# One ring of eight PSUM banks, the rope product kept in its bank, and the scores issued ahead of the values

### What does this kernel compute?

```python
xn = _layernorm(x, axis=-1)
s = _L0_attn_ref(xn, wq, wk, wv, wo)   # window of 128 keys, rope on q and k
g = _silu(_L0_ffn_ref(xn, w_gate, w_up, w_down, s_gate, s_up, s_down))
x = x + s * g
...
q = _rope(q, pos); k = _rope(k, pos)
scores = jnp.einsum('bqhgd,bshd->bhgqs', qg, k) * sm_scale
attn = jax.nn.softmax(jnp.where(allowed[None, None, None], scores, neg), axis=-1)
out = jnp.einsum('bhgqs,bshd->bqhgd', attn, v).reshape(B, S, N_Q_HEADS * HEAD_DIM)
return out @ wo
```

### What does the change do?

All eight banks become one ring, which also carries the first transposes of x, scores, transposes of P, values and output; which product gets which bank is laid down at build time from a table of estimated durations. The semaphores of those products are replaced by two for each bank, filled and freed. The scores' two banks are signalled one by one instead of together. The cosine product of the rope is written back into the chunk's bank, and the addition reads the bank and writes SBUF; the bank is freed by the addition, and the wait for the SBUF buffer moves from the product to the addition. In TensorE's order the scores of the tile after next stand in front of the values of this tile. The first part of the transposed P now signals one counter only where a second part follows. The orders of the other engines stay as they are.

```diff
-RING = (5, 6, 7)
+RING = range(8)
...
 PSUM_JOBS = ("x", "total", "w", "q", "g", "t", "d")
+TAKES = {"x0": 0.5, "x": 0.5, "total": 0.2, "w": 0.5, "q": 0.3, "g": 0.9, "t": 0.45, "d": 2.4, "v": 0.5, "p": 0.45, "pv": 1.4,
+         "wo": 2.75, "s": 0.7}
+HELD = {"x0": 4.0, "x": 2.5, "total": 1.0, "w": 2.0, "q": 1.5, "g": 2.5, "t": 1.5, "d": 4.0, "v": 2.0, "p": 2.5, "pv": 2.5,
+        "wo": 5.0, "s": 5.0}
+HALF = 1.4
 def ring_places():
+    spot, turns, back, opened, now = {}, {b: 0 for b in RING}, {b: 0.0 for b in RING}, set(), [0.0]
     def begin(key):
+        b = min((b for b in RING if b not in opened), key=back.get)
         spot[key] = (b, turns[b])
         turns[b] += 1
         opened.add(b)
+        now[0] = max(now[0], back[b])
+    def end(key, takes, held):
+        now[0] += takes
+        back[spot[key][0]] = now[0] + held
         opened.discard(spot[key][0])
     def whole(key):
         begin(key)
+        end(key, TAKES[key[0]], HELD[key[0]])
+    def piece(p, held):
         if p is not None:
+            key = ("chunk", p[1], p[3])
+            if p[4] == 0:
+                begin(key)
+                now[0] += HALF
+            else:
+                end(key, HALF, held)
+    def chunk(block, c):
+        for half in range(2):
+            piece((0, block, block, c, half), 3.0)
+    def scores(tile):
+        for b in range(2):
+            whole(("s", tile, b))
+    for t in range(TPB):
+        if t in (TPK, TPK + 2):
+            chunk(0, (t - TPK) // 2)
+        whole(("x0", t))
+    for c in range(2, NCH):
+        chunk(0, c)
+    chunk(1, 0)
+    scores(0)
     whole(("v", 0))
+    scores(1)
+    chunk(1, 1)
+    whole(("p", 0))
     for n in range(TPB * ITERS):
         it, j = divmod(n, TPB)
         for place in "ABCD":
             if place == "A":
+                piece(piece_at(it, j, 0), 6.0)
+                piece(piece_at(it, j, 1), 14.0 if j == 0 else 5.0)
                 if j % TPK == TPK - 1 and n < TPB * ITERS - 1:
                     whole(("v", 2 * it + j // TPK + 1))
+            elif place == "B":
+                if n + 2 < TPB * ITERS:
+                    scores(n + 2)
+                whole(("pv", n))
+            elif place == "C":
+                piece(piece_at(it, j, 2), 7.0)
+                if n + 1 < TPB * ITERS:
+                    whole(("p", n + 1))
+            else:
+                whole(("wo", n))
             for job in JOBS.get((n, place), ()):
                 if job[0] in PSUM_JOBS:
                     whole(job)
...
             def scores(tile, block, j):
                 wait(pe, s_qklo, QK * (block + 1) - 1)
-                wait(pe, s_merged, tile)
                 j %= TPB
                 first = j == 0
                 keys = slice(j * P, (j + 1) * P) if first else slice((j - 1) * P, (j + 1) * P)
                 for h in range(GROUP):
                     if h == GROUP - 1:
                         wait(pe, s_qklo, QK * (block + 1))
-                    dst = bank_s[h // 2][:, (h % 2) * 2 * P + 2 * P - n:(h % 2) * 2 * P + 2 * P]
+                    key = ("s", tile, h // 2)
+                    bank = claim(key) if h % 2 == 0 else bank_of(key)
+                    dst = bank[:, (h % 2) * 2 * P + 2 * P - n:(h % 2) * 2 * P + 2 * P]
                     for i, (q, k) in enumerate(((q_hi, k_hi), (q_hi, k_lo), (q_lo, k_hi))):
                         ins = pe.matmul(dst, q_tile(q, h, par, t), k[:, keys], start=(i == 0), stop=(i == 2))
-                ins.then_inc(s_scores, 1)
+                    if h % 2 == 1:
+                        complete(ins, key)
             def transpose_p(tile, it, j):
+                key = ("p", tile)
+                bank = claim(key)
                 pe.wait_ge(s_prob, tile + 1)
-                wait(pe, s_ptc, tile)
-                wait(pe, s_ptp, (TPB - 1) * it + max(j - 1, 0))
                 for h in range(GROUP):
-                    ins = pe.transpose(bank_pt[:, h * P:(h + 1) * P], prob[:, j % 2, h, :], ident)
-                ins.then_inc(s_ptr, 1)
+                    ins = pe.transpose(bank[:, h * P:(h + 1) * P], prob[:, j % 2, h, :], ident)
+                complete(ins, key)
             def values(tile, it, j):
-                block = 2 * it + j // TPK
+                block, key = 2 * it + j // TPK, ("pv", tile)
                 freed(pe, ("v", block))
-                wait(pe, s_ohi, tile)
-                wait(pe, s_olo, tile)
+                bank = claim(key)
                 for before in range(min(j, 1) + 1):
                     if before == 0:
                         pe.wait_ge(s_pcl, tile + 1)
                     else:
-                        wait(pe, s_ppl, (TPB - 1) * it + j)
+                        pe.wait_ge(s_ppl, (TPB - 1) * it + j)
                     hi, lo = (a[:, before, :, :].rearrange("p h n -> p (h n)") for a in (pt_hi, pt_lo))
                     for i, (a, b) in enumerate(((v_hi, hi), (v_lo, hi), (v_hi, lo))):
-                        ins = pe.matmul(bank_pv[:, :], a[:, j - before, :], b, start=(before == 0 and i == 0),
+                        ins = pe.matmul(bank[:, :], a[:, j - before, :], b, start=(before == 0 and i == 0),
                                         stop=(before == min(j, 1) and i == 2))
-                ins.then_inc(s_pv, 1)
+                complete(ins, key)
             def output(tile, it, j):
-                pe.wait_ge(s_olo, tile + 1)
-                wait(pe, s_acc, tile)
+                key = ("wo", tile)
+                bank = claim(key)
+                freed(pe, ("pv", tile))
                 order = (0, 2, 1, 3)
                 for h in order:
                     if j == 0 and h < 2:
...
                     elif j == 0:
                         pe.wait_ge(s_wlo2, 2 * it + h - 1)
                     for i, (o, w) in enumerate(((o_hi, wo_hi), (o_hi, wo_lo), (o_lo, wo_hi))):
-                        ins = pe.matmul(bank_wo[:, :], o[:, h, :], w[:, h, :],
+                        ins = pe.matmul(bank[:, :], o[:, h, :], w[:, h, :],
                                         start=(h == order[0] and i == 0), stop=(h == order[-1] and i == 2))
-                ins.then_inc(s_wo, 1)
+                complete(ins, key)
             def transpose_weights(k):
...
                 if j % TPK == TPK - 1 and n < TPB * ITERS - 1:
                     transpose_v(2 * it + j // TPK + 1)
                 jobs(n, "A")
-                values(n, it, j)
                 if n + 2 < TPB * ITERS:
                     scores(n + 2, 2 * it + (j + 2) // TPK, j + 2)
+                values(n, it, j)
                 jobs(n, "B")
                 project(piece_at(it, j, 2))
                 if n + 1 < TPB * ITERS:
...
             def swap(block, par, c):
                 key, r, slot = ("chunk", block, c), QK * block + c, (par + c) % 2
                 filled(act, key)
-                wait(act, s_rot, r - 1)
+                if r > 1:
+                    freed(act, ("chunk", *divmod(r - 2, QK)))
                 half = HD // 2
                 act.activation(rot_b[0:half, slot, :], bank_of(key)[half:P, :], ACT.Copy).then_inc(s_swap, 1)
                 act.activation(rot_b[half:P, slot, :], bank_of(key)[0:half, :], ACT.Copy).then_inc(s_swap, 1)
...
                 ins.then_inc(s_pexp, 1)
             def high_o(tile):
-                act.wait_ge(s_pv, tile + 1)
-                wait(act, s_wo, tile)
-                act.activation(o_hi[:, :, :], heads(bank_pv[:, :]), ACT.Copy).then_inc(s_ohi, 1)
+                key = ("pv", tile)
+                filled(act, key)
+                if tile > 0:
+                    filled(act, ("wo", tile - 1))
+                act.activation(o_hi[:, :, :], heads(bank_of(key)[:, :]), ACT.Copy).then_inc(s_ohi, 1)
             def absolute(n):
...
                     else:
                         (swap, high)[step](*done)
-                act.wait_ge(s_ptc, n + 1)
-                wait(act, s_pv, n)
+                if j > 0:
+                    act.wait_ge(s_ptc, (TPB - 1) * it + j)
+                else:
+                    freed(act, ("p", n))
+                if n > 0:
+                    filled(act, ("pv", n - 1))
                 act.activation(pt_hi[:, 0, :, :], pt[:, 0, :, :], ACT.Copy).then_inc(s_pch, 1)
                 if j > 0:
-                    act.wait_ge(s_ptp, (TPB - 1) * it + j)
+                    freed(act, ("p", n))
                     act.activation(pt_hi[:, 1, :, :], pt[:, 1, :, :], ACT.Copy).then_inc(s_pph, 1)
                 jobs(n - 1, "C")
                 if s == 2 and late(it, j):
...
             def rotate_a(block, par, c):
                 key, r, slot = ("chunk", block, c), QK * block + c, (par + c) % 2
                 dve.wait_ge(s_swap, 2 * (r + 1))
+                dve.tensor_tensor(bank_of(key)[:, :], bank_of(key)[:, :], cos_sin[:, 0, par * BLK:(par + 1) * BLK],
+                                  ALU.mult).then_inc(s_rot_a, 1)
+            def rotate(block, par, c):
```

(131 more changed lines are left out.)

11 lines of the change are left out of this document (4 added, 7 removed).

### Where does the old version spend its time?

The page is one execution under the profiler, slowest core; times in us unless marked ns, Lnnn a source line. Parts: engine busy times, 40 slices in busy tenths (PEclk is TensorE's granted clock), DMA queues, the critical chain, the costliest instruction groups (busy, mean ns, idle before and its releaser), DMA issues.

```text
span 1606.9 us, 24744 instructions
## 1 busy us (share of the span) xinstructions
PE 1511.5 (94%) x7736; PEld 1200.2 (75%) x7736; DVE 1203.7 (75%) x2064; ACT 1027.3 (64%) x2635; POOL 922.2 (57%) x770
## 2 busy tenths in 40 slices
PE   6899999999999999998889999999999999999997
PEld 5677777777778787776777777777777777777775
DVE  6777777777777777786677787777877876778786
ACT  4666766667676767666666666656666665566653
POOL 4555555555555555556465664657555666576666
PEclk9899999999999999998999999999999999999998
DMA  6011202122120212014222110111110111101132
GB/s 203 20 44 43 76 27 64 55 63 63 43 73 25 83 43 68 27 49 141 69 91 71 33 43 24 37 37 30 37 43 27 59 35 53 46 24 50 44 125 79
DMA packets 87745, 91.13 MB, mean 57 GB/s; under 512 B 6016, under 2 KB 62208, under 8 KB 87488
## 3 DMA queue, kind: packets, MB, share of 16 engines
q1 hardware_dynamic: 87616, 89.54, 17.7%
HBM read 79.04 MB, written 10.49 MB: 56 GB/s over the span
## 4 chain that ended last, share of the span: by engine, by line
PE 34%; DVE 25%; ACT 17%; issue 16%; POOL 6%; DMA 1%; DVEq 0%; ACTq 0%; SPq 0%; POOLq 0%
PE bank L585 11%; PE bank L648 8%; DVE rot_a L1017 5%; ACT prob L830 4%; PE bank L634 4%; PE bank L610 4%; DVE prob L1030 3%; PE bank L680 3%; DVE pt L1271 3%; DVE wo_lo L1306 2%; DVE rot_a L1010 2%; ACT rot_b L772 2%; POOL q_lo L1348 2%; ACT pt_hi L952 2%; ACT rot_b L771 2%
## 5 line engine op out<-in xcount | busy, mean ns | idle before, releaser
L585 PE MATMUL bank<-xn_hi,w_hi 128*128 128x512 f32 x768 | 319.3, 416 | 11.1 <-DVE w_gu L1156 3.1
L585 PE MATMUL bank<-xn_hi,w_lo 128*128 128x512 f32 x768 | 303.2, 395 | 0.0
L585 PE MATMUL bank<-xn_lo,w_hi 128*128 128x512 f32 x768 | 303.0, 395 | 0.0
L1357 POOL TENSOR_TENSOR prob<-prob,rinv 128x512 f32<-128x512 f32 x128 | 133.5, 1043 | 279.0 <-DVE rinv L1039 278.4
L1348 POOL TENSOR_TENSOR q_lo<-rot_a,q_hi 128x512 fp32r<-128x512 f32 x128 | 166.1, 1297 | 206.3 <-ACT q_hi L786 206.3
L1335 POOL TENSOR_TENSOR rot_b<-rot_b,cos_sin 128x512 f32<-128x512 f32 x160 | 218.2, 1364 | 27.0 <-ACT rot_b L772 26.8
L648 PE MATMUL bank<-wo_hi,o_hi 128*128 128x512 f32 x512 | 217.3, 424 | 11.2 <-DVE o_lo L1131 5.3
L952 ACT ACTIVATE pt_hi<-pt 128x512 fp32r<-128x512 f32 x128 | 81.0, 633 | 222.3 <-DVE pt L1271 220.2
L1010 DVE TENSOR_TENSOR rot_a<-bank,cos_sin 128x512 f32<-128x512 f32 x160 | 110.0, 687 | 147.8 <-ACT rot_b L772 146.2
L648 PE MATMUL bank<-wo_hi,o_lo 128*128 128x512 f32 x512 | 202.3, 395 | 0.0
L648 PE MATMUL bank<-wo_lo,o_hi 128*128 128x512 f32 x512 | 201.8, 394 | 0.0
(11 more groups left out here) (125 smaller groups left out, 3425.9 us busy)
## 6 DMA issues: line engine op xcount, KB each, us to landing
raw<-in_L_attn_wq_dram SPq DMA_DIRECT2D x64, 256.0 KB, 2.9
raw<-in_L_attn_wo_dram SPq DMA_DIRECT2D x64, 256.0 KB, 2.8
raw<-in_L_attn_wk_dram SPq DMA_DIRECT2D x16, 256.0 KB, 2.9
raw<-in_L_attn_wv_dram SPq DMA_DIRECT2D x16, 256.0 KB, 2.9
xt<-in_L_attn_x_dram SPq DMA_DIRECT2D x16, 256.0 KB, 3.4
x_rows<-in_L_attn_x_dram SPq DMA_DIRECT2D x3, 1024.0 KB, 8.0
raw<-in_L_ffn_w_gate_dram SPq DMA_DIRECT2D x5, 512.0 KB, 3.9
raw<-in_L_ffn_w_up_dram SPq DMA_DIRECT2D x5, 512.0 KB, 4.1
```

Source lines behind the costliest of these rows:

```text
L585: ins = pe.matmul(bank[:, :], w[:, c, k, :], xs[:, k, cols], start=(k == 0 and i == 0), stop=(k == KT - 1 and i == 2))
L1357: pool.tensor_tensor(cur, cur, over_keys(rinv[:, j % 2, :]), ALU.mult).then_inc(s_prob, 1)
```

### How fast was the old version?

| | before |
|---|---|
| median of 3 runs | 1604.58 us (1604.45 to 1609.56) |
| profiled execution, its own time | 1608.7 us |
| its span in the trace | 1606.9 us |
| granted TensorE clock, mean | 0.987 |
| busy: PE (matmul) | 1511.5 us, 94% |
| busy: PEld (weight load) | 1200.2 us, 75% |
| busy: DVE (VectorE) | 1203.7 us, 75% |
| busy: ACT (ScalarE) | 1027.3 us, 64% |
| busy: POOL (GpSimd) | 922.2 us, 57% |

### What happened to the run time?

New time over old: 0.9853, so faster.

The changed kernel takes 1582.77 us (1581.69 to 1583.7, 4 runs) beside 1605.62 us for the kernel before in the same comparison: a ratio of 0.9853, interval 0.9834 to 0.9872. The profiled execution's span is 1581.7 us with a mean granted clock of 0.992.

The account below looks back on a forecast made before the run. The prediction took TensorE as the bound, busy 1511.5 of 1606.9 us. Its terms, 22 + 3 + 5 - 7, made about 23 us less: 1582 us, between 1562 and 1606.

Parts of the forecast that it names:

- The step on the rope: Rope addition reading a bank: near 690 ns, 64 us less of VectorE, off the critical path; 3 us in the sum.
- The step on the order: Scores in front of values: 1.42 us of matmuls cover nearly all of the values' wait for P's low half, minus 22 us.
- the earlier demand for q's low half: Scores ask for it 1.4 us sooner at 31 block borders; about paid by the quicker addition, 0 to minus 5 us.
- The way in which the forecast saw it end slower: Scores' wait for q's low half grows 1.4 us at all 31 borders, 43 us: about 1627 us; slower had chance 0.13.
- The step on the ring: Eight banks in place of three: some 5 us saved of claims waiting for a product to free a bank.
- The step on o's low half: Output's wait for it, 5.3 us, grows by 5 to 10 us without scores between values and output; 7 in the sum.
- The step on the bound: TensorE bounds the kernel, busy 1511.5 of 1606.9 us, so only its 95 us of idle time can be won.

### Why the total came out right though its terms were wrong

The forecast of 1582 us met the measured 1582.8 us, and its direction and size hold. Its account of where the 23 us come from does not: it summed 22 us from the scores in front, 3 from the rope and 5 from the ring, less 7 for a new wait. Three of these terms were far off and cancelled, so that the total met is luck. By the runs with one part undone, in the order ring, rope, order:

```
                                   us        step
kernel before                    1606.1
ring of eight alone              1587.9     -18.2
and the rope product in its bank 1548.4     -39.5
and the scores in front          1582.8     +34.4
```

The steps depend on each other: with the rope product in SBUF the scores in front cost 79.1 us (1587.9 to 1667.0), not 34.4.

**The main cause of the gain is the rope addition that reads its product from a PSUM bank and so no longer stands behind GpSimd.** With the product put back into SBUF and nothing else undone the kernel takes 1667.0 us instead of 1582.8; with the values in front of the scores it is 1587.9 instead of 1548.4. The other two parts cannot explain a gain of 23 us: the ring gives 18, and the order takes 34.

*The step on the rope.* The forecast took it for 64 us less of VectorE that mattered only a little, worth 3 us. It has little to do with VectorE's load: with 160 useless instructions of 408 ns put behind the additions, the changed kernel takes 1581.6 us, as without them. What matters is when one addition ends. In the trace before, the 81 additions that began with no GpSimd instruction running took 0.68 us, none more than 0.69; the 79 that began within one took 1.50 us on the mean, up to 1.80, and nearly all ended 0.55 us after that instruction did. The mean of 1087 ns is a mixture of the two. Reading a bank, all 160 took 0.67 to 0.69 us, though 82 of them began within a GpSimd instruction. The two additions, before and after, by shortest, median and longest (ns):

```profile
L1017 DVE TENSOR_TENSOR rot_a<-rot_a,rot_b x160: 673/692/1801, 27.7 to 1544.2; 128x512 f32<-128x512 f32 x160
...
L1070 DVE TENSOR_TENSOR rot_a<-bank,rot_b x160: 673/681/693, 27.7 to 1519.4; 128x512 f32<-128x512 f32 x160
```

The Trainium skill, SBUF — State Buffer, section "Who interferes with whom", has this rule: "A DVE instruction with two SBUF inputs contends with a GpSimd instruction that reads SBUF". The trace agrees, with the two groups at 0.68 and 1.50 us.

The changed kernel's own trace has the comparison too. VectorE's low half of P (pt_lo) still reads two operands from SBUF: the 81 of 208 that began within a GpSimd instruction took 1.14 us on the mean, the others 0.69. Of the 32 low halves of output weights (wo_lo), 31 began so and took 1.57 us, the other one 0.68. So the collision is gone from the rope's addition alone; what it would be worth to take it from these two was not tried.

One block border shows how the stall reaches TensorE. With the product in SBUF and the scores in front, the timelines of VectorE, GpSimd, ScalarE and TensorE have these rows (start us, us, engine, line); L1069 is the addition, L1414 and L1506 are GpSimd's own reads of SBUF, L1410 the low half of q, L827 its high part, L810 and L811 the swaps of the next chunk:

```profile
557.67 1.28 DVE L1069 TENSOR_TENSOR rot_a<-rot_a,rot_b 128x512 f32<-128x512 f32 x1
...
560.89 0.69 DVE L1062 TENSOR_TENSOR rot_a<-bank,cos_sin 128x512 f32<-128x512 f32 x1 [0.74 <-ACT rot_b L811]
561.55 1.25 DVE L1342 TENSOR_TENSOR pt_lo<-pt,pt_hi 128x512 fp32r<-128x512 f32 x1
562.72 1.76 DVE L1069 TENSOR_TENSOR rot_a<-rot_a,rot_b 128x512 f32<-128x512 f32 x1
...
557.12 1.28 POOL L1414 TENSOR_TENSOR w_lo<-raw,w_hi 128x512 fp32r<-128x512 f32 x1
559.69 1.29 POOL L1410 TENSOR_TENSOR q_lo<-rot_a,q_hi 128x512 fp32r<-128x512 f32 x1 [1.29 <-ACT q_hi L827]
560.93 1.31 POOL L1397 TENSOR_TENSOR rot_b<-rot_b,cos_sin 128x512 f32<-128x512 f32 x1
562.20 1.73 POOL L1506 TENSOR_TENSOR pt_lo<-pt,pt_hi 128x512 fp32r<-128x512 f32 x1
565.22 1.27 POOL L1410 TENSOR_TENSOR q_lo<-rot_a,q_hi 128x512 fp32r<-128x512 f32 x1 [1.29 <-ACT q_hi L827]
...
558.98 0.63 ACT L827 ACTIVATE q_hi<-rot_a 128x512 fp32r<-128x512 f32 x1 [2.61 <-DVE rot_a L1069]
559.64 0.60 ACT L810 ACTIVATE rot_b<-bank 64x512 f32<-64x512 f32 x1
560.26 0.59 ACT L811 ACTIVATE rot_b<-bank 64x512 f32<-64x512 f32 x1
...
566.54 0.58 PE L648 MATMUL bank<-k_hi,q_hi 128*128 128x256 f32 x1 [3.28 <-POOL q_lo L1410]
```

The same border in the changed kernel:

```profile
512.73 0.68 DVE L1070 TENSOR_TENSOR rot_a<-bank,rot_b 128x512 f32<-128x512 f32 x1
...
516.00 1.25 DVE L1343 TENSOR_TENSOR pt_lo<-pt,pt_hi 128x512 fp32r<-128x512 f32 x1
517.18 0.68 DVE L1070 TENSOR_TENSOR rot_a<-bank,rot_b 128x512 f32<-128x512 f32 x1
...
512.17 1.29 POOL L1415 TENSOR_TENSOR w_lo<-raw,w_hi 128x512 fp32r<-128x512 f32 x1
...
516.66 1.75 POOL L1507 TENSOR_TENSOR pt_lo<-pt,pt_hi 128x512 fp32r<-128x512 f32 x1
518.60 1.26 POOL L1411 TENSOR_TENSOR q_lo<-rot_a,q_hi 128x512 fp32r<-128x512 f32 x1 [0.19 <-ACT q_hi L828]
...
519.91 0.38 PE L648 MATMUL bank<-k_hi,q_hi 128*128 128x256 f32 x1 [1.60 <-POOL q_lo L1411]
```

Two additions stand in one chain, by way of ScalarE: when the first one ends (558.95), ScalarE rounds the high part of q and only then swaps the next chunk's halves; the second chunk's products wait for the swaps, and behind its cosine product VectorE makes a low half of P (1.25 us in both kernels) before the second addition. The two additions are longer by 0.60 and 1.08 us, 1.68 together, and that is what TensorE waits more, 3.28 against 1.60 us. A cost of 0.4 us on the mean was in truth 1.7 us at this border.

*The step on the order.* The forecast gave the scores in front 22 us, by the values' wait that they cover, and called the earlier demand for q's low half "about paid". The cover came, 25.1 to 2.6 us. The price was mis-sized: with the rope product in its bank, putting the scores in front raised the wait for q's low half from 0.5 to 23.0 us, and the later values made the next P, the output weights' low halves and o's late as well (13.6, 8.6 and 11.4 us of waits in place of 5.6, 4.7 and 9.0). Keeping the values in front at the borders between blocks of four tiles alone gave back about 20 us; the other 14 or so are lost in the rounds without a border. That one wait was covered said nothing on the time, since the operand demanded sooner sits at the end of a longer chain. The way in which the forecast saw it end slower was just this one, a wait for q's low half that grows by 43 us. It is what the new order alone does to the kernel before: that wait grew by 45.8 us, from 14.2 to 60.0, though the time came to 1688.9 us, 83 us slower, and not to the 1627 of the forecast.

*The step on the ring.* It was put at 5 us, by the waits of a product for a free bank, and gave 18.2 us alone. The waits for a bank that the rope's product held add up to 8.2 us in the kernel before and are gone with eight banks; other waits fell and grew beside them, so that the rows account for some 7 us in all. What gives the rest stays open. It is not the clock: at a mean granted clock of 0.993 the kernel before had spans of 1604.3 and 1605.3 us, that with the ring alone 1586.8.

*The step on o's low half.* The forecast let the output's wait for it grow by 5 to 10 us, as the scores no longer stand between values and output. It grew from 5.3 to 11.4 us, but the reason given carries 2.4 us of this: with the ring alone it was 7.8 us, and with the rope product in its bank and the values still in front 9.0.

*The step on the bound.* The forecast took TensorE's 95 us of idle time for all that can be won. In the two profiled executions the idle time fell by 6.3 us, from 95.4 to 89.1, and the span by 25.2; the other 18.9 us lie in TensorE's busy time, 1511.5 and 1492.6 us with 7736 matmuls in both. So sums of waits could not give the gain. Some 8 us of it may be the clock of these two executions, as an estimate from granted means of 0.987 and 0.992; the rest is not settled.

### What carries over to other kernels?

Before an order is changed on an engine that is the bound, follow both operands back: the wait that the new order covers, and the chain behind the operand that it asks for sooner; a short cover (1.4 us here) is worth less than a stall at the end of a long chain. A group's mean that lies between two clusters (0.68 and 1.50 us) can point to a collision: look at single instructions beside what the other engine ran, and when a VectorE instruction with two SBUF operands stands in a chain beside GpSimd, leave one operand in PSUM. When several changes come together, time each one undone before one is credited: here the best of these kernels, 1548.4 us, is the change without its third part.

### What did the runs show of the hardware?

A stall of TensorE cost more than its own length. At the border of the kernel with the product in SBUF, windows of the stall and of what followed read (window, us, busy us and instructions of each engine, granted clock, DMA share, GB/s):

```profile
561.00:566.50 5.50, 2.26 (x15) 1.86 (x13) 4.08 (x4) 3.02 (x11) 4.20 (x3) 0.93 0.19 74
566.50:570.00 3.50, 3.46 (x10) 2.78 (x11) 0.18 (x1) 1.27 (x5) 1.04 (x1) 0.50 0.00 0
```

TensorE was idle for most of the first stretch, and in the next it was granted 0.50 of its rate, the lower of its two levels (1.2 of 2.4 GHz), while it was busy throughout: the matmuls of 512 columns started 0.43 us apart there, against 0.23 us at the full clock. In the changed kernel, whose stall there was 1.60 us, the granted clock read 1.00 in the stretch of the stall and in the one behind it. Over the execution the mean granted clock was 0.963 with the product in SBUF, with 25 stretches at the lower level, and 0.992 in the changed kernel, with 7. As an estimate, 0.037 of 1665.8 us less 0.008 of 1581.7 us is 49 of the 84 us between them. By two executions of the kernel with the product in SBUF, 1665.8 us at 0.963 and 1651.1 us at 0.975, it would be some 36 us. That is how 160 additions, each 0.42 us longer on the mean (1105 against 682 ns, 68 us in all), could cost more than their own length.

GpSimd pays too, where it begins second. In the trace before, of its 480 sine products and low halves of 128x512, the 56 that began while a VectorE instruction with two SBUF operands was running took 1.71 us on the mean, the other 424 1.30; in the changed kernel it was 52 with 1.73 and 428 with 1.30. The rows at 562.20 (1.73 us) and 516.66 (1.75 us) above are two of them, each begun within VectorE's low half of P. Means by group hide it: q's low half took 1297 ns before and 1294 ns after, since only one of its 128 began so before (1.73 us) and none after.
